# Two loads change places on SyncE's queue in the second unit of a batch

### Which function is being tuned?

```python
x = x + attn(layernorm(x), Wq, Wk, Wv, Wo)      # q, k rotated; softmax(q k^T / sqrt(8) + causal) v, then Wo
h = layernorm(x)
logits = h @ w_router.T                          # 16 experts, top 1
score = sigmoid(logits) * one_hot(argmax(logits))
routed = sum_e (up_e * silu(gate_e)) @ down_e    # gate_e, up_e from (score_e * h) @ gate_up_e
shared = (silu(h @ w_gate.T) * (h @ w_up.T)) @ w_down.T
x = x + routed + shared
```

### Which lines change?

In the loop over units, the call of `load_maxima(u + 1)` moves ahead of the call of `load_slot(b + 1, 0)`, which exists only in the second unit of a batch (g = 1) of the first three batches. Every other unit issues its loads in the order it had.

```diff
                 if g == 1 and 0 < b < B - 1:
                     send_keys(b + 1)
+                if u + 1 < U:
+                    load_maxima(u + 1)
                 if g == 1 and b + 1 < B:
                     load_slot(b + 1, 0)
-                if u + 1 < U:
-                    load_maxima(u + 1)
                 if g == 0 and 0 < b < B - 1:
                     send_queries(b + 1)
```

### What did one profiled run look like?

The page is one execution under the profiler, slowest core; times in us unless marked ns, Lnnn a source line. Parts: engine busy times, 40 slices in busy tenths (PEclk is TensorE's granted clock), DMA queues, the critical chain, the costliest instruction groups (busy, mean ns, idle before and its releaser), DMA issues.

```text
span 300.7 us, 6509 instructions
## 1 busy us (share of the span) xinstructions
PE 260.1 (87%) x2153; PEld 126.5 (42%) x2175; DVE 222.6 (74%) x636; ACT 159.1 (53%) x305; POOL 134.7 (45%) x202
## 2 busy tenths in 40 slices
PE   8788987889879999789699889899997788999981
PEld 3433434334435444345154435243564423555541
DVE  7789898788798889998589998545776514666660
ACT  1240267477557557466377667566422307777750
POOL 2100976034795535782621421621467601445554
PEclk9999999999999999989799999999999999999997
DMA  7364428622556532427604520121022253333100
GB/s 219 126 209 138 124 79 243 177 88 62 141 157 200 144 93 63 136 82 241 167 11 143 145 57 4 54 76 34 0 74 88 88 167 91 99 105 91 44 12 0
DMA packets 29592, 32.10 MB, mean 107 GB/s; under 512 B 3720, under 2 KB 23310, under 8 KB 29548
## 3 DMA queue, kind: packets, MB, share of 16 engines
q1 hardware_dynamic: 28024, 28.53, 32.5%
q0 software_dynamic: 1536, 3.16, 3.1%
HBM read 18.67 MB, written 13.13 MB: 106 GB/s over the span
## 4 chain that ended last, share of the span: by engine, by line
PE 41%; DVE 20%; POOL 13%; issue 11%; DMA 7%; SPq 4%; ACT 2%; POOLq 0%; DVEq 0%
DVE mxp L1033 9%; PE a L779 7%; PE ot L628 6%; PE b L544 5%; POOL pt L1523 3%; DMA qst<-m 3%; PE p L560 3%; PE b L800 2%; PE a L654 2%; DVE pt L1407 2%; PE a L518 2%; SPq L430 1%; PE ot L800 1%; PE b L790 1%; POOL t L1500 1%
## 5 line engine op out<-in xcount | busy, mean ns | idle before, releaser
L846 ACT ACTIVATE pt<-b 128x512 f32<-128x512 f32 x160 | 92.9, 597 | 58.3 <-PE b L544 56.6
L1523 POOL TENSOR_SCALAR_AFFINE_SELECT pt<-pt 128x512 f32<-128x512 f32 x64 | 40.3, 641 | 91.0 <-ACT pt L846 91.0
L1033 DVE TENSOR_REDUCE mxp<-a 128x4 f32<-128x512 f32 x107 | 72.1, 684 | 10.9 <-remote 4.7
L544 PE MATMUL b<-qst,kst 54*128 54x512 bf16 (+3 forms) x256 | 61.4, 306 | 12.1 <-DMA qst<-m 8.3
L628 PE MATMUL ot<-pt,vaug 128*32 128x256 f32 (+3 forms) x512 | 48.1, 451 | 5.3 <-issue 3.2
L544 PEld LDWEIGHTS b<-qst,kst 54*128 54x128 bf16 x256 | 17.7, 94 | 64.1 <-ACT pt L846 32.1
L518 PE MATMUL a<-kst,qst 48*128 48x128 bf16 (+1 forms) x342 | 41.6, 235 | 1.7 <-DVE mxp L1033 0.9
L1033 DVE TENSOR_REDUCE mxp<-b 128x4 f32<-128x512 f32 x53 | 36.2, 684 | 4.0 <-PE b L518 1.6
L1586 POOL DMA_INDIRECT out<-pt x24 | 23.3, 971 | 32.6 <-DVE pt L1400 28.9
L779 PE MATMUL a<-wgu_sb,pt 128*64 x48 | 22.8, 598 | 1.6 <-DVE pt L1414 1.6
L782 PE MATMUL a<-pt 128*64 128x512 f32 x48 | 22.8, 598 | 0.0
(11 more groups left out here) (198 smaller groups left out, 475.9 us busy)
## 6 DMA issues: line engine op xcount, KB each, us to landing
wgu_sb<-in_w_gu SPq DMA_DIRECT2D x16, 256.0 KB, 3.2
rows_scr<-zrow SPq DMA_DIRECT2D x12, 257.0 KB, 3.6
pt<-rows_scr SPq DMA_DIRECT2D x24, 128.5 KB, 2.2
qst<-q_scr SPq DMA_DIRECT2D x30, 96.0 KB, 3.2
kst<-k_scr SPq DMA_DIRECT2D x30, 96.0 KB, 3.2
wdn_sb<-in_w_dn SPq DMA_DIRECT2D x16, 128.0 KB, 3.3
q_scr<-parts SPq DMA_DIRECT2D x4, 384.0 KB, 2.6
k_scr<-parts SPq DMA_DIRECT2D x4, 384.0 KB, 3.8
```

What stands on the lines that cost most here:

```text
L544: mm = pe.matmul(to[:, col:col + KEY_WIDTH[kt]], kst[rows_z, slot_, kt * P:(kt + 1) * P], qst[rows_z, slot_, kt * P:S], start=True, stop=True,
L846: nc.scalar.activation(pt[:, u % 2, S * i:S * (i + 1)], b_ring[c % len(b_ring)][:, :], ACT.Exp, scale=SCALE).then_inc(b_read, 1)
L1033: nc.vector.tensor_reduce(to, scores, AX.X, ALU.max).then_inc(a_read, 1)
L1523: nc.gpsimd.affine_select(out=v, in_=v, pattern=[[0, HU], [1, P]], compare_op=ALU.is_ge, fill=fill, base=0, channel_multiplier=-1).then_in ...
```

### What were the times without the change?

| | before |
|---|---|
| time, median of 3 | 301.26 us (300.75 to 301.36) |
| profiled execution | 302.43 us, span 300.7 us |
| TensorE (PE) busy | 260.1 us, 87% |
| VectorE (DVE) busy | 222.6 us, 74% |
| ScalarE (ACT) busy | 159.1 us, 53% |
| GpSimd (POOL) busy | 134.7 us, 45% |
| mean granted TensorE clock | 0.983 |
| SyncE's waits at line 430 for the copy to `m12` | 70.2 us, 12 times |

### Did it help?

Run time went up by 2.0%.

| | before | after |
|---|---|---|
| time, median | 301.09 us (300.75 to 301.36, 4 runs) | 306.95 us (304.50 to 311.33, 4 runs) |
| ratio after to before | | 1.0197 (95% interval 1.0149 to 1.0245) |
| profiled execution | 302.43 us, span 300.7 us | 311.33 us, span 309.6 us |
| mean granted TensorE clock in it | 0.983 | 0.958 |
| TensorE (PE) busy | 260.1 us, 87% | 267.5 us, 86% |

Every engine does the same work in the same order; only SyncE's order differs.

What follows compares the result with a forecast made beforehand. The chain of waits was taken to run through the maxima loads and the first key-major matmul. Savings of 1.98 + 1.05 = 3.03 us, less 0.4 us for dense VectorE, gave 298.6 us, range 297.3 to 300.6.

Steps and rivals of the forecast that it cites:

- The slot loads slip by about 1.5 us, but are needed three units later.: SyncE's loads of the next batch's slot, second unit: about 1.5 us later, with their data needed only three units on.
- TensorE stood still for 2.44 us: Batch 2, end of second unit: TensorE waits 2.44 us for the maxima until 146.76; the change starts the matmul 1.98 us sooner.
- the forecast saving of 3.03 us: Batch 2: 1.98 us of shorter stall plus 1.05 us of low clock, expected to reach the end before a 0.4 us discount.
- If the short stall leaves the clock alone, another 1.05 us goes.: Unit opening behind batch 2's stall: 3.65 us at clock 0.53 against 2.60 one unit before; 1.05 us saved without low clock.
- I count nothing: Batch 1, second unit: nothing waits for the maxima there, so no gain was counted.
- The rival named: After 150 us VectorE and GpSimd absorb the earlier start, clock falls elsewhere, adding 1 us: 301.9 us; no separate chance given.

### Why was the prediction wrong?

The main cause of the slowdown is that the first slot of the next batch, its queries and keys for four heads, arrives too late. Before, SyncE issued the four loads of this slot while it would have waited for ScalarE's copy of the maxima anyway. In a second execution of the kernel before, of 299.33 us, they ended at 141.83 us and the copy at 142.05, and TensorE then waited 0.46 us for the maxima. With the change they start after the copy and two more issues. In an execution of 305.73 us TensorE waited 2.38 us for them in batch 2 and 1.26 us in batch 1, and behind the longer wait the granted clock was 0.53 for 6.6 us.

- "The slot loads slip by about 1.5 us, but are needed three units later." This step failed first. The query side runs two units ahead of the key side, so slot 0 of the next batch is read at the start of the very next unit, one matmul after the maxima rows. The slip was too small as well. By the rows it came from it is about 2.4 us (the copy's end at 141.86 and 1.54 us for two issues, against 140.98); measured against the start of the copy, the first slot load went from 1.39 us ahead (140.10 to 141.49) to 2.23 us behind (142.77 to 145.00), 3.62 us. With the slot loads issued before the keys are sent, reading the scratch of the batch already there (so that four heads of three batches get the wrong queries and keys), the maxima started right behind the copy as with the change, no wait for the slot was left, and the kernel took 299.41 us, 0.9972 of before (0.9936 to 1.0008). So early maxima cost nothing, and a late slot does.
- "TensorE stood still for 2.44 us", of which 1.98 us were to be saved. This was true of the one execution profiled and was taken for a property of the kernel. From one copy of the maxima to the next, batch 2 took 13.59 us in it (141.30 to 154.89) and 10.40 us in the second execution: the forecast saving of 3.03 us, stall and low clock together, was about right for that execution, and in the second there was nothing to save. Two things made the stall. The maxima loads started 2.00 us behind the copy's end in the first execution and 0.02 us in the second; 1.06 us of the difference is one slot load that held SyncE for 1.48 us, and 0.42 us in the second, for a reason that no run shows. The rest is that the copy ahead of SyncE's slot loads came late and the copy behind them didn't: the two were 10.88 us apart in the first execution and 11.92 us in the second, while SyncE needed 9.98 and 9.93 us from the one maxima load to the next slot load. In the first the clock had been 0.66 from 126 to 131 us, in the second it was 1.00 there. The copy in that stretch came 2.55 us behind VectorE's last step for its maxima (127.87 to 130.42), against 1.30 us in the second (128.27 to 129.57); the next copy came 2.84 us behind that step in both. How often the kernel before runs into such a stall isn't shown.
- "If the short stall leaves the clock alone, another 1.05 us goes." The mechanism is right, and it worked against the change. Behind the 2.38 us stall the granted clock was 0.53 over 6.6 us. The work from the first query-side matmul to the key-side matmul after the transposes took 155.50 - 149.00 = 6.50 us, against 149.21 - 145.28 = 3.93 us at a clock of 1.00: 2.57 us. The Trainium skill, page "TensorE: Matmul & The Clock Gate", section "What's actually happening", says that the array's default is the throttled state and activity releases it; the granted clock of 0.53 right behind the stall, and of 1.00 from 155.6 to 160 us, agrees.
- In batch 1, where TensorE waited for neither load, "I count nothing". There the change could only lose. From the first key-side to the first query-side matmul it was 100.86 - 99.21 = 1.65 us after, and 0.01 us before (99.56 to 99.57).
- The sum that the traces give, for these two executions on one chip: 1.64 us in batch 1; in batch 2 2.45 us (2.77 us between those two matmuls, less 0.32 us before) and 2.57 us of low clock; ahead of batch 1's stall the changed kernel is 0.35 us early (99.21 against 99.56). Together 6.31 us, of 304.0 - 297.6 = 6.4 us. Nothing was absorbed behind 150 us.
- The rival named, that later engines absorb an earlier start, was about a gain that wasn't there; the time of 301.9 us given with it was too low as well.

Swapped in batch 2 alone the kernel was 1.0092 of before (1.0030 to 1.0153). Swapped in batch 1 alone it was 1.0005 (0.9957 to 1.0053), a loss that the timed runs don't resolve although its trace shows a stall of 1.40 us. Together that is about half of the loss of the whole change, 1.0197 (1.0269 the second time); batch 0 was not swapped alone, and where the other half of the timed loss lies isn't shown. With the old order, but the wait for the copy put ahead of the slot loads, the lower two of four runs took 303.48 and 306.14 us, and the stall in batch 2 was 2.91 us: the time in front of that wait is what the old order had for free.

The Trainium skill, page "DMA: Bandwidth & Descriptors", section "Anatomy of one DMA — SWDGE (gpsimd) path", says that a semaphore wait happens on the issuing sequencer before dispatch, and not in the DMA engines. SyncE's queue agrees: in the execution of 305.73 us it had no wait left for the slot's data, and the slot loads still started only at 145.00 us, behind the maxima issued at 143.35 for 1.54 us.

### What carries over to other kernels?

Before two loads change places, find the first reader of each in the consumer's program order, with its unit offset, and not from the tile's name or batch. A load that is ready early belongs in front of a wait that the issuing engine has to do anyway; behind it, it starts late by the wait and by every issue put ahead of it. A stall read from one execution is not yet a property of the kernel: look for what is unusual ahead of it, such as a stretch of low clock or one long issue, and look at a second execution.

### What did the runs show of the hardware?

In 25 runs on one chip the unchanged kernel ran at mean granted clocks from 0.951 to 0.997, with times from 299.33 to 306.55 us. In the eight profiled executions, the five with a long wait at the start of batch 2's third unit (2.44, 2.41, 2.33, 2.91 and 2.38 us) had a stretch at half clock behind it, and the three with 0.45 or 0.46 us had a clock of 1.00 there. How long it lasts was not steady: two executions of the changed kernel with stalls of 2.41 and 2.38 us stayed low for about 16 and 6.6 us. A wait of 1.27 us ahead of 125.38 us in the first profile of the kernel before stood ahead of its low clock of 0.66; a wait of 1.28 us at the same place in the second left the clock at 1.00. Of the four slot loads in batch 2, one held SyncE for 1.48 us in one execution and one for 1.06 us in another; all the rest took 0.33 to 0.46 us.
